# The order of VectorE's rectification in a ternary layer, and an expert product with its tokens in rows

## The edit

In the ternary stage VectorE's rectification of its tile moves from before all four squares to just before the fourth. In the experts stage the second product takes the hidden values as the stationary operand, 128 tokens at a time, and the weights as the moving one; the answers come out with tokens on the partitions, their transposes are gone, and the bias is a row repeated on all partitions, added in one operation and followed by the gates in the next. The rows have three buffers in place of four.

```diff
--- before.py
+++ after.py
@@ -1009,13 +1009,13 @@
             def square(group):
                 b = group.of(2)
                 wait_part(dve, squares_summed, group, STREAMS - 1, lag=2)
-                wait_part(dve, hidden_ready, group, STREAMS - 1)
-                wait_part(dve, squared_ready, group, STREAMS - 1, lag=1)
-                nc.vector.tensor_scalar(relu[:, STREAMS - 1, :], hidden_banks[STREAMS - 1], 0.0, None, ALU.max).then_inc(last_relu_ready, 1)
                 for s in streams:
                     if s < STREAMS - 1:
                         wait_part(dve, relu_ready, group, s, STREAMS - 1)
                     else:
+                        wait_part(dve, hidden_ready, group, s)
+                        wait_part(dve, squared_ready, group, s, lag=1)
+                        nc.vector.tensor_scalar(relu[:, s, :], hidden_banks[s], 0.0, None, ALU.max).then_inc(last_relu_ready, 1)
                         wait_tile(dve, last_relu_ready, group)
                     nc.vector.tensor_tensor(squared[:, b, s, :], relu[:, s, :], relu[:, s, :], ALU.mult).then_inc(squared_ready, 1)
 
@@ -2489,28 +2489,28 @@
     fc1_T = sb("fc1_T", [P, EXPERTS, chunks, P])
     fc2 = sb("fc2", [P, EXPERTS, chunks, P])
     fc1_bias = sb("fc1_bias", [P, EXPERTS, chunks])
-    fc2_bias = sb("fc2_bias", [P, EXPERTS])
+    fc2_bias = sb("fc2_bias", [P, EXPERTS, P])
     gate_T = sb("gate_T", [P, EXPERTS])
     pad_rows = sb("pad_rows", [P, tiles * 2])
     weights_loaded, gate_loaded, copied = sem("weights_loaded"), sem("gate_loaded"), sem("copied")
     loads = [(fc1_T[:, :, :, :].rearrange("p e c d -> p (e c d)"), fc1_w),
              (fc2[:, :, :, :].rearrange("p e c d -> p (e c d)"), fc2_w),
              (fc1_bias[:, :, :].rearrange("p e c -> p (e c)"), fc1_b),
-             (fc2_bias[:, :], bass.AP(fc2_b.tensor, fc2_b.offset, [[1, P], [P, EXPERTS]])),
+             (fc2_bias[:, :, :].rearrange("p e d -> p (e d)"), row_on_all(fc2_b, EXPERTS * P)),
              (pad_rows[:, :], constants["pad_rows"])]
     with nc.Block() as block:
         @block.sync
         def _(sp):
             sp.dma_start(gate_T[:, :], gate_w).then_inc(gate_loaded, 16)
             for tile, source in loads:
-                sp.dma_start(tile, source, allow_slow_non_contiguous=True).then_inc(weights_loaded, 16)
+                sp.dma_start(tile, source).then_inc(weights_loaded, 16)
             sp.wait_ge(gate_loaded, 16)
             sp.wait_ge(weights_loaded, 16 * len(loads))
     capacity_slots(ph, nc, g, sb, sem, psum, send, copied, route_T, gate_T, row_to, constants, capacity)
 
     groups = EXPERTS * capacity // width
     per_expert = groups // EXPERTS
-    BUFS, CHUNK = 4, 8
+    BUFS, CHUNK = 3, 8
     rows_sent = sem("rows_sent")
     rows_loaded = [sem(f"rows_loaded_{b}") for b in range(BUFS)]
     rows_turned = sem("rows_turned")
@@ -2519,7 +2519,6 @@
     hidden_ready = sem("hidden_ready")
     expert_ready = sem("expert_ready")
     biased_ready = sem("biased_ready")
-    answers_turned = sem("answers_turned")
     pad_found = sem("pad_found")
     index_ready = sem("index_ready")
     answers_ready = sem("answers_ready")
@@ -2595,28 +2594,21 @@
 
             def contract(n):
                 if n >= 2:
-                    pe.wait_ge(answers_ready, n - 1)
+                    pe.wait_ge(biased_ready, n - 1)
                 for c in range(chunks):
                     pe.wait_ge(hidden_ready, chunks * n + c + 1)
-                    last = nc.tensor.matmul(sum_bank[n % 2], fc2[:, n // per_expert, c, :], hidden_buf[:, n % 2, c, :],
-                                            start=c == 0, stop=c == chunks - 1)
+                    for s in range(STREAMS):
+                        last = nc.tensor.matmul(sum_bank[n % 2][:, P * s:P * s + P], hidden_buf[:, n % 2, c, P * s:P * s + P],
+                                                fc2[:, n // per_expert, c, :], start=c == 0 and s == 0, stop=c == chunks - 1,
+                                                skip_group_check=True)
                 last.then_inc(expert_ready, 1)
-
-            def turn_answers(n):
-                pe.wait_ge(biased_ready, n + 1)
-                for s in range(STREAMS):
-                    last = nc.tensor.transpose(sum_bank[n % 2][:, P * s:P * s + P], biased[:, n % 2, s, :], g.ident[:, :])
-                last.then_inc(answers_turned, 1)
 
             turn(0)
             for n in range(groups):
                 expand(n)
                 if n + 1 < groups:
                     turn(n + 1)
-                if n >= 1:
-                    turn_answers(n - 1)
                 contract(n)
-            turn_answers(groups - 1)
 
         @block.scalar
         def _(act):
@@ -2649,24 +2641,14 @@
                 dve.wait_ge(pad_found, n + 1)
                 nc.vector.tensor_tensor(answer_row[:, b, :], rows[:, b, :, P], pad_row[:, b, :], ALU.add).then_inc(index_ready, 1)
 
-            def gate_answers(n):
-                dve.wait_ge(answers_turned, n + 1)
-                nc.vector.tensor_tensor(answers[:, n % BUFS, :, :], sum_bank[n % 2].rearrange("p (s d) -> p s d", d=P),
-                                        bcast(rows[:, n % BUFS, 0, P + 1:ROW], [(ROW, STREAMS), (0, P)]), ALU.mult).then_inc(answers_ready, 1)
-
-            def add_bias(n):
-                dve.wait_ge(expert_ready, n + 1)
-                if n >= 2:
-                    dve.wait_ge(answers_turned, n - 1)
-                nc.vector.tensor_scalar(biased[:, n % 2, :, :].rearrange("p s n -> p (s n)"), sum_bank[n % 2],
-                                        fc2_bias[:, n // per_expert:n // per_expert + 1], None, ALU.add).then_inc(biased_ready, 1)
-
             for n in range(groups):
                 rows_for(n)
-                if n >= 1:
-                    gate_answers(n - 1)
-                add_bias(n)
-            gate_answers(groups - 1)
+                dve.wait_ge(expert_ready, n + 1)
+                nc.vector.tensor_tensor(biased[:, n % 2, :, :], sum_bank[n % 2].rearrange("p (s d) -> p s d", d=P),
+                                        bcast(fc2_bias[:, n // per_expert, :], [(0, STREAMS), (1, P)]), ALU.add).then_inc(biased_ready, 1)
+                dve.wait_ge(biased_ready, n + 1)
+                nc.vector.tensor_tensor(answers[:, n % BUFS, :, :], biased[:, n % 2, :, :],
+                                        bcast(rows[:, n % BUFS, 0, P + 1:ROW], [(ROW, STREAMS), (0, P)]), ALU.mult).then_inc(answers_ready, 1)
 
             for c in range(tiles // CHUNK):
                 part = slice(c * CHUNK, (c + 1) * CHUNK)
```

## The computation

```python
# layer 1: ternary weights, activations quantized to 8 bits
def bitlinear(x, norm_w, w):
    x_norm = rmsnorm(x, norm_w)
    return jnp.einsum('bsd,hd->bsh', activation_quant(x_norm), weight_quant(w))   # forward value
...
h = bitlinear(x, norm1_w, w1)                        # 128 -> 512
h = act_scale * jnp.square(jax.nn.relu(h)) + act_bias
y = bitlinear(h, norm2_w, w2)                        # 512 -> 128

# layer 2: 8 experts, two per token, each with room for 2048 tokens
de = disp.reshape(E, cap, Dm)
h = jax.nn.relu(jnp.einsum('ecd,ehd->ech', de, fc1_w) + fc1_b)     # 128 -> 512
eo = jnp.einsum('ech,ehd->ecd', h, fc2_w) + fc2_b                  # 512 -> 128
gathered = eo.reshape(E * cap, Dm)[flat_idx]
out = jnp.sum(gathered * (gates * w)[:, :, None], axis=1)
```

## Baseline

| | before |
|---|---|
| time, median of 3 | 4141.82 us (4137.7 to 4142.2) |
| profiled execution: time, span | 4139.2 us, 4137.4 us |
| PE, share of the span | 74% |
| DVE | 64% |
| ACT | 51% |
| POOL | 46% |
| ternary stage, 1200 to 1400 us: busy PE, DVE, ACT, POOL | 92.20, 162.09, 164.11, 76.84 us; granted clock 0.61 |
| experts stage, 2500 to 2700 us: busy PE, DVE, ACT, POOL | 200.00, 43.52, 82.85, 98.69 us; granted clock 1.00 |

### One profiled run, no edit

The page is one execution under the profiler, slowest core; times in us unless marked ns, Lnnn a source line. Parts: engine busy times, 40 slices in busy tenths (PEclk is TensorE's granted clock), DMA queues, the critical chain, the costliest instruction groups (busy, mean ns, idle before and its releaser), DMA issues. The chain is left out here.

```text
span 4137.4 us, 85617 instructions
## 1 busy us (share of the span) xinstructions
PE 3081.1 (74%) x30388; PEld 2355.5 (57%) x30388; DVE 2662.2 (64%) x7428; ACT 2093.8 (51%) x4467; POOL 1921.0 (46%) x1821
## 2 busy tenths in 40 slices
PE   4999159999944469999995019949993899733994
PEld 3877036666623358888884004527783677632553
DVE  4777766666568768888885102237777677565655
ACT  3776025555558748888882004417662566411331
POOL 3665111111123347777761564426663566376442
PEclk9999569999956579999996559969996899755997
DMA  3000023333281033333321112240000993011225
GB/s 76 13 14 6 2 75 129 127 131 131 115 138 35 1 96 103 102 96 104 100 78 44 40 53 67 67 111 14 13 12 1 148 156 37 34 47 47 66 66 157
DMA packets 277102, 295.21 MB, mean 71 GB/s; under 512 B 41942, under 2 KB 228186, under 8 KB 276186
## 3 DMA queue, kind: packets, MB, share of 16 engines
q1 hardware_dynamic: 251738, 251.29, 24.9%
q0 software_dynamic: 16640, 34.37, 2.4%
q10 hardware_dynamic: 8320, 4.19, 0.3%
HBM read 132.62 MB, written 157.16 MB: 70 GB/s over the span
## 5 line engine op out<-in xcount | busy, mean ns | idle before, releaser
L1325 POOL TENSOR_TENSOR l1x_rstd<-l1x_var_eps,minus_half 128x1 f32<-128x1 f32 x64 | 37.0, 578 | 505.6 <-DVE l1x_var_eps L1525 505.6
L2969 POOL DMA_INDIRECT regions_out<-l3e_answers,l3e_answer_row x136 | 135.3, 995 | 156.3 <-DVE l3e_answers L3101 153.0
L2553 POOL DMA_INDIRECT rows_out<-l2f_answers,l2f_answer_row x128 | 122.5, 957 | 140.8 <-DVE l2f_answers L2654 111.0
L405 POOL TENSOR_TENSOR l3a_probs<-l3a_probs,l3a_negmax 128x1024 f32<-128x1024 f32 x64 | 121.6, 1900 | 137.7 <-DVE l3a_negmax L623 137.7
L405 POOL TENSOR_TENSOR l3x_probs<-l3x_probs,l3x_negmax 128x1024 f32<-128x1024 f32 x64 | 121.6, 1900 | 135.1 <-DVE l3x_negmax L623 135.1
L405 POOL TENSOR_TENSOR l0x_probs<-l0x_probs,l0x_negmax 128x1024 f32<-128x1024 f32 x64 | 121.6, 1900 | 135.0 <-DVE l0x_negmax L623 135.0
L1140 PE MATMUL l1f_psum<-ident,l1f_hidden_rounded 128*128 128x128 f32 x256 | 65.4, 425 | 140.9 <-ACT l1f_hidden_rounded L1201 127.9
L3014 PE MATMUL l3e_psum<-l3e_w_in,l3e_rows_T 128*128 x272 | 155.1, 653 | 19.3 <-issue 15.3
L3053 ACT ACTIVATE l3e_rows_T<-l3e_psum,l3e_ln_shift,l3e_ln_scale 128x128 f32<-128x128 f32 x136 | 62.2, 457 | 205.5 <-PE l3e_psum L3007 205.5
L2635 ACT ACTIVATE l2f_hidden_buf<-l2f_psum,l2f_fc_bias 128x512 f32<-128x512 f32 x128 | 87.9, 687 | 144.3 <-PE l2f_psum L2593 144.3
L1488 ACT COPY l1x_next_values<-l1x_psum 128x512 f32<-128x512 f32 x128 | 74.9, 585 | 166.0 <-PE l1x_psum L1399 166.0
(11 more groups left out here) (509 smaller groups left out, 11012.9 us busy)
## 6 DMA issues: line engine op xcount, KB each, us to landing
regions_in<-zeros SPq DMA_DIRECT2D x1, 33800.0 KB, 236.9
next_keys<-l1x_next_keys SPq DMA_DIRECT2D x64, 512.0 KB, 2.6
next_values<-l1x_next_values SPq DMA_DIRECT2D x64, 512.0 KB, 2.8
l2x_keys_T<-next_keys SPq DMA_DIRECT2D x64, 512.0 KB, 4.1
l2x_values<-next_values SPq DMA_DIRECT2D x64, 512.0 KB, 3.6
l3e_rows<-regions_in SPq DMA_DIRECT2D x136, 65.0 KB
rows_in<-zeros SPq DMA_DIRECT2D x1, 8320.0 KB, 60.7
l2f_rows<-rows_in SPq DMA_DIRECT2D x32, 260.0 KB, 2.7
```

The source lines that it names most:

```text
L405: nc.gpsimd.tensor_tensor(probs[:, s, :].rearrange("p (h k) -> p h k", k=SEQ), probs[:, s, :].rearrange("p (h k) -> p h k", k=SEQ), bcast( ...
L2553: pool.indirect_dma_start(rows_out[:, :], bass.IndirectOffsetOnAxis(answer_row[:, n % BUFS, s:s + 1], 0), answers[:, n % BUFS, s, :], None ...
L2969: pool.indirect_dma_start(rows_out[:, :], bass.IndirectOffsetOnAxis(answer_row[:, b, :], 0), answers[:, b, :], None).then_inc(answers_sent ...
```

## Measured

Run time went down by 0.78%.

The changed kernel takes 4107.4 us, the median of four executions (4105.81 to 4111.13), against 4140.25 us (4137.7 to 4142.2), now also of four, for the kernel before: 32.9 us less, ratio 0.9922 with a 95% interval of 0.9905 to 0.9939. The profiled execution took 4107.78 us, its span is 4105.7 us.

The account below looks back on a forecast made before the run. It took layer 2's experts stage as bound by TensorE and the ternary layer by a loop of VectorE, ScalarE and TensorE. 5.5 + 0.7 + 5 = 11 us off 4141.8 gave 4131 us, between 4121 and 4141.

Parts of the forecast that it names:

- The ternary term: Ternary layer: first square starts earlier, fourth ends at about 1311.3 instead of 1311.64; 0.3 us for 16 groups, 5 us.
- The experts term: Layer 2's experts stage: answer transposes go, product becomes 32 records; group from 3.87 to about 3.7 us, 5.5 us in all.
- The rival: Experts product: 32 records paced by weight loads near 0.19 us take 6.0 us, kernel 4210 us; slower given 0.09.
- The last answers' shorter end: End of layer 2's experts stage: the last answers skip one transpose round, 0.7 us saved.
- Three row buffers in place of four: Experts stage: the third rows buffer holds, since a load is asked for a whole group before it is needed.
- The bias load: Experts stage: a broadcast bias load replaces 1024 four-byte elements; counted as zero.

## Review

### Why the prediction missed the size

Of the 33 us, the main part comes from the ternary layer: with that part alone the kernel was 20.8 us faster (4117.72 against 4138.52 us), with the experts part alone 9.7 us (4128.83). The cause in the ternary layer is when VectorE's fourth square ends. In most groups of the kernel before it ended 5.46 us behind ScalarE's first rectification, after the change 4.27 us, and the interval between groups fell from 16.73 to 15.53 us.

Two things made it late. First, VectorE's own rectification stood ahead of all squares and waited for the fourth of TensorE's products, which ran at the lower clock (granted clock 0.50, four products in 1.89 us). Second, the fourth square came while GpSimd was at a product of two operands in SBUF, and was not done until 0.55 us behind its end: 1.775 us instead of the 0.685 of the others, so 1.09 us of standing. The change puts the rectification, whose input lies in PSUM, into the time that GpSimd takes. It runs its usual 0.68 us there, and the square behind it stands for only 0.37 us (1.05 less 0.68). As an estimate from these numbers, 0.7 of the 1.2 us that a group gains are standing that is gone, and the other 0.5 are mostly the wait for the fourth product.

The standing was tried by itself: with GpSimd made to wait for the squares, and nothing else changed, the squares took 2.49 us instead of 3.57 and the kernel was 11 us faster. The wait for the fourth product was not taken out alone. With the rectification between the first square and the second it was gone, but two squares stood behind GpSimd, and so was the gain: interval 17.21 us, 4139.46 against 4138.52 us. With TensorE's products reordered so that VectorE's tile came first, the rectification still ahead of all squares, wait and standing both went away in 14 of 16 groups: the interval was 14.9 us and the kernel 28.5 us faster.

The Trainium skill, "SBUF — State Buffer", section "Who interferes with whom", says that a VectorE instruction with two SBUF inputs contends with a GpSimd instruction that reads SBUF. The same section says that the ports the two share are an exclusive lock, and that the order of issue decides who blocks. The traces agree that one of the two is held up and the other not: the square (1.775 us against 0.685) where its record starts 0.04 us or more behind GpSimd's, and GpSimd's product (1.841 us against 1.265) where the square's record starts 0.03 us behind. The GpSimd record starts first in both cases, so which of the two was issued first these records do not show. The rectification from PSUM is not held up (0.68 us), and neither is GpSimd's product beside it (1.27 us).

Point by point:

- The ternary term, forecast at 0.3 us for each of 16 groups and 5 us in all: this is the step that failed. The mechanism was named (the square stands behind GpSimd, whose start follows the first square), and it held: the square ends 0.55 us behind GpSimd's first product before and after. But the size was read from one group, and this was the one with the shortest interval, 15.93 us against a mean of 16.73. There the granted clock was 0.92 during the four products, VectorE's rectification could start 0.50 us behind ScalarE's, and ScalarE then idled 0.34 us for the first square, which was taken as the gain. In the group at 1239 us, which is like most, the clock was 0.50, the rectification started 1.28 us behind, and ScalarE idled 1.13 us. The forecast counted the rectification's own 0.6 us and no wait for the fourth product ahead of it; the change takes this wait out too, so a group gains 1.2 us and the stage 19.7. Against the group that was read, the fourth square's end moved from 4.68 to 4.27 us, 0.4 us, near the 0.3 forecast.
- The experts term, forecast at 0.17 us for each of 32 groups and 5.5 us in all: the product came to 3.57 us and not 3.7, so the gain is 0.30 us for a group and 9.9 us for the stage with its shorter end. The spacing of 0.115 us was a mean over 16 records of another stage, whose first two start 0.162 us apart and all others 0.112; in the changed product the spacing is 0.112 us from the first record on, and no gap stands at the seam.
- The rival, a product paced by its weight loads of 0.19 us: it did not happen. 32 records in a row kept 0.112 us each.
- The last answers' shorter end, forecast at 0.7 us: from the end of the last product to the end of the stage it is 42.5 us instead of 43.4, 0.9 less.
- Three row buffers in place of four were enough: turns waited for loaded rows 186.1 us in sum, next to 186.0 before, all at the stage's start.
- The bias load, now a row repeated on all partitions, was counted as zero and cost about 1 us: 19.7 and 19.8 us from the first weight load to the first rows made for sending in the two kernels that have it, 18.8 to 19.1 in the five others.
- Stages that the change does not touch moved too: layer 2's attention +4.0 us, layer 3's second attention -8.2 us. The former took 737 to 742 us in the seven kernels of this case. The latter took 391.4 us before, 383.2 changed, 383.0 with the ternary part alone, 389.8 with the experts part alone, 383.0 with the rectification second, 391.2 with TensorE's order changed and 386.5 with GpSimd waiting, in no order by what was changed. It goes with the clock: in the three that took 389.8 us and more, the granted clock fell back to 0.50 for about 10 us some 29 us into the stage, in the four others it did not. Of 22 executions of the kernel before, four took 4127.9 to 4129.9 us and the others 4134.1 to 4141.6, so a swing of this size comes without any edit. Why a given run has it was not tried, and 3.4 of the 31.7 us between the profiled executions are left without a shown cause.

Layer 3's second attention, 5 us windows of the same distance from the stage's start, first of the kernel before, then of the changed one:

```profile
3234.30:3239.30 5.00, 3.19 (x33) 2.33 (x32) 3.96 (x8) 3.45 (x9) 3.42 (x3) 0.91 1.23 167
3239.30:3244.30 5.00, 5.00 (x36) 4.22 (x35) 0.97 (x6) 2.23 (x7) 3.41 (x3) 0.50 1.23 158
3244.30:3249.30 5.00, 5.00 (x39) 4.19 (x23) 3.66 (x10) 2.42 (x8) 1.43 (x1) 0.57 1.23 159
```

```profile
3210.50:3215.50 5.00, 3.19 (x36) 2.38 (x36) 3.96 (x10) 3.62 (x11) 3.42 (x3) 1.00 1.02 177
3215.50:3220.50 5.00, 4.97 (x53) 3.97 (x51) 3.41 (x12) 3.74 (x12) 3.42 (x3) 1.00 1.06 178
3220.50:3225.50 5.00, 4.62 (x50) 3.88 (x51) 4.10 (x13) 2.97 (x8) 3.42 (x3) 1.00 1.16 165
```

The column behind the five busy times is the granted clock: 0.91, 0.50, 0.57 in the first, 1.00 throughout in the second. TensorE is busy for all of the two slow windows but starts 36 and 39 matmuls where the other starts 53 and 50.

### What to carry to other kernels

Read the interval of a software pipeline from all its groups and not from one: here the group that was read was the fastest, at another clock, and the term came out at a quarter. When a VectorE operation on two SBUF operands stands behind GpSimd, as the fourth square did here, try VectorE work whose input lies in PSUM in the time of GpSimd's instruction (20.8 us here); moving an operation earlier gained nothing where two squares then met GpSimd. And try the order in which TensorE makes its tiles: making VectorE's tile first (28.5 us) was worth more than the reordering on VectorE, though part of that hung on a few hundredths of a microsecond in who came first.

### What the runs showed of the hardware that was not expected

A wait added to GpSimd made the kernel 11 us faster, because a short GpSimd product of 1.27 us had drawn a VectorE square out to 1.775 us, and this lay on the loop of the ternary stage. Even a VectorE product of four elements on each partition, 0.16 us otherwise, took 0.61 us beside GpSimd.

Which of the two is held up went with a difference of about 0.01 us: with the square's record 0.041 us or more behind the start of GpSimd's product, the square took 1.77 us and the product 1.27; with 0.030 us or less, the square took 0.68 and the product 1.84. The recorded times of GpSimd are rough, but no group of any of these runs departs from this.

A float32 matmul of 128 columns with new weights for each record ran at 0.112 us for each of 32 records in a row while each weight load's own record lasted 0.192 us, so in this run the weight load's duration did not set the pace.

Ahead of the experts stage, the load behind the bias load took 7.615 us to issue in the kernel before, where the bias came as 1024 elements of four bytes, and 0.532 us after, where it comes as repeated rows. The first rows for sending were not made earlier for it; they came 0.9 us later.
